# The last head of a tile's division moved from VectorE to GpSimd, between two graph-attention layers

## What was changed

The division of the last head of each tile in layer 1 goes from VectorE (one instruction that multiplies and adds) to GpSimd, as two instructions with a wait between them. GpSimd does that for tiles 0 to 4 before its first store of q, and from there on one tile's division ahead of each store; the stores of the last four tiles follow. The exponential waits for GpSimd's part as well as for VectorE's. A semaphore elsewhere (`ends_ready`) is given up for the new one.

```diff
                 def exp_hidden(t, k):
                     act.wait_ge(LS[0]["h_ready"], t + 1)
-                    gate(LS[0]["u_ready"], t + 1)
+                    act.wait_ge(last_head, 2 * t + 2)
+                    gate(LS[0]["u_ready"], t + 2)
...
-                for t in range(NT):
+                def scatter(t):
                     pool.wait_ge(s["qk_copied"], 2 + (WT if l == 0 else 0) + t + 1)
                     nc.gpsimd.indirect_dma_start(
                         qfill[l], bass.IndirectOffsetOnAxis(ap=start_at[0:TN, t:t + 1], axis=0),
                         qk_node[0:TN, t, 0:R * H], None).then_inc(s["q_scattered"], 16)
+
+                def divide_last_head(t):
+                    u = node_sum(0, t)[:, HM - 1, :]
+                    nc.gpsimd.tensor_scalar(u, u, small[0:TN, c_z][:, (t + 1) * HM - 1:(t + 1) * HM], None, ALU.mult
+                                            ).then_inc(last_head, 1)
+                    pool.wait_ge(last_head, 2 * t + 1)
+                    nc.gpsimd.tensor_tensor(u, u, brow[0:TN, (HM - 1) * (D // HM):], ALU.add).then_inc(last_head, 1)
+
+                if l == 1:
+                    pool.wait_ge(LS[0]["u_ready"], 1)
+                for t in range(NT):
+                    if l == 1:
+                        divide_last_head(t)
+                        if t >= 4:
+                            scatter(t - 4)
+                    else:
+                        scatter(t)
+                for t in range(NT - 4, NT) if l == 1 else ():
+                    scatter(t)
...
-            nc.vector.tensor_copy(tile_end[0:1, 0:NT - 1], St[0:1, 1:NT]).then_inc(ends_ready, 1)
-            dve.wait_ge(ends_ready, 1)
+            link(nc.vector.tensor_copy(tile_end[0:1, 0:NT - 1], St[0:1, 1:NT]))
...
                     def divide(t, add):
-                        for h in range(H):
+                        for h in range(H - 1):
...
                     dve.sem_inc(s["h_ready"], 2)
+                    dve.sem_inc(s["u_ready"], 1)
                     divide(0, brow[0:TN, :]).then_inc(s["u_ready"], 1)
```

More of the change, by code:

```diff
@@ L312, in rgat_kernel @@
             ("cnt_ready", "etab_src", "etab_stored", "steps_ready", "ev_gathered", "rows_ready", "turned", "lanes_ready"))
-        ends_ready, tiles_stored, tiles_ready = (sem(n) for n in ("ends_ready", "tiles_stored", "tiles_ready"))
+        last_head, tiles_stored, tiles_ready = (sem(n) for n in ("last_head", "tiles_stored", "tiles_ready"))
         start_ready, cursor_ready, sort_step, sort_moved = (sem(n) for n in
```

## The computation

```
def rgat_conv(x, W, q, k, b, src, dst, etype, heads, out_ch, n_nodes):
    xr = jnp.einsum('nd,rdf->rnf', x, W)
    oi = xr[etype, dst]
    oj = xr[etype, src]
    alpha = jax.nn.leaky_relu(oi @ q + oj @ k, NEG_SLOPE)
    m = jax.ops.segment_max(alpha, dst, num_segments=n_nodes)
    e = jnp.exp(alpha - m[dst])
    z = jax.ops.segment_sum(e, dst, num_segments=n_nodes)
    a = e / (z[dst] + EPS)
    msg = (a[:, :, None] * oj.reshape(-1, heads, out_ch)).reshape(-1, heads * out_ch)
    return jax.ops.segment_sum(msg, dst, num_segments=n_nodes) + b
h = jax.nn.elu(rgat_conv(x, W1, q1, k1, b1, src, dst, edge_type, HEADS1, OUT1, n))
out = rgat_conv(h, W2, q2, k2, b2, src, dst, edge_type, HEADS2, OUT2, n)
x = _layernorm(x + out)
```

## Where the time went without the edit

| | |
|---|---|
| median of 3 runs | 3020.32 us |
| profiled execution, its own time | 3023.55 us |
| its span | 3021.9 us |
| mean granted TensorE clock | 0.966 of full speed |
| PE busy | 2714.5 us (90%) |
| ScalarE (ACT) busy | 1129.4 us (37%) |
| VectorE (DVE) busy | 1044.2 us (35%) |
| GpSimd (POOL) busy | 1731.3 us (57%) |
| the stage between the layers | about 1576 to 1657 us of the span |

### Profiler output for the unedited kernel

The page is one execution under the profiler, slowest core; times in us unless marked ns, Lnnn a source line. Parts: engine busy times, 40 slices in busy tenths (PEclk is TensorE's granted clock), DMA queues, the critical chain, the costliest instruction groups (busy, mean ns, idle before and its releaser), DMA issues.

```text
span 3021.9 us, 44927 instructions
## 1 busy us (share of the span) xinstructions
PE 2714.5 (90%) x10749; PEld 1771.2 (59%) x10749; DVE 1044.2 (35%) x2056; ACT 1129.4 (37%) x3158; POOL 1731.3 (57%) x1798
## 2 busy tenths in 40 slices
PE   8879898999989999999978879899999899999998
PEld 7745454555558888888876545555555444444444
DVE  8320401122167777777776000000001222222222
ACT  2311100011138878788866001010101454554544
POOL 1356766666336656566544666666660666666665
PEclk9989989999999999999999989999999999999999
DMA  7532232222248888888863321222122888888887
GB/s 238 166 83 48 53 99 73 63 78 73 78 135 262 267 259 267 259 262 267 257 187 104 96 77 52 74 62 56 49 59 62 274 279 281 277 278 289 285 290 236
DMA packets 163296, 503.02 MB, mean 166 GB/s; under 512 B 59466, under 2 KB 59873, under 8 KB 162713
## 3 DMA queue, kind: packets, MB, share of 16 engines
q0 software_dynamic: 99824, 354.55, 38.2%
q1 hardware_dynamic: 54987, 143.82, 15.0%
q10 hardware_dynamic: 8396, 3.49, 0.5%
HBM read 414.42 MB, written 87.24 MB: 166 GB/s over the span
## 4 chain that ended last, share of the span: by engine, by line
PE 73%; another core or an unknown queue 12%; issue 7%; DVE 3%; DMA 2%; ACT 2%; ACTq 0%; POOL 0%; DVEq 0%; SPq 0%; POOLq 0%
PE banks L661 29%; PE banks L770 20%; PE banks L793 9%; PE banks L789 9%; PE banks L557 2%; DMA ring<-xr_table,row_idx 1%; PE banks L519 1%; PE banks L573 1%; DVE ring L1214 1%; ACT ring L927 1%; PE banks L544 1%; DVE big L1512 1%; PE banks L682 1%; ACT work L955 0%
## 5 line engine op out<-in xcount | busy, mean ns | idle before, releaser
L661 PE MATMUL banks<-work 128*125 128x384 f32 x3600 | 1240.6, 504 | 110.8 <-ACT ring L927 82.6
L1172 POOL DMA_INDIRECT ring<-xr_table,row_idx x880 | 839.3, 954 | 556.7 <-PE banks L770 187.5
L661 PEld LDWEIGHTS banks<-work 128*125 128x125 f32 x3600 | 692.8, 194 | 630.5 <-ACT ring L927 106.9
L1150 POOL DMA_INDIRECT big<-k_table,row_idx x830 | 800.9, 965 | 418.8 <-issue 233.6
L770 PE MATMUL banks<-ring,work 128*125 128x193 f32 x3520 | 636.2, 334 | 67.5 <-issue 41.1
L770 PEld LDWEIGHTS banks<-ring,work 128*125 128x125 f32 x3520 | 569.2, 188 | 134.6 <-issue 93.7
L955 ACT ACTIVATE work<-work,wE 128x125 f32<-128x125 f32 x1760 | 554.5, 390 | 148.0 <-PE banks L770 109.4
L927 ACT COPY ring<-banks 125x384 f32<-125x384 f32 x300 | 140.0, 481 | 1242.6 <-remote 563.2
L1512 DVE TENSOR_TENSOR big<-big,banks 125x772 f32 x440 | 421.7, 958 | 178.3 <-PE banks L770 141.4
L789 PE MATMUL banks<-ring,work 128*125 128x384 f32 x880 | 366.3, 498 | 41.8 <-issue 28.3
L793 PE MATMUL banks<-ring,work 128*125 128x386 f32 x880 | 370.0, 502 | 14.9 <-issue 14.8
(11 more groups left out here) (226 smaller groups left out, 999.9 us busy)
## 6 DMA issues: line engine op xcount, KB each, us to landing
xr_table<-ring SPq DMA_DIRECT2D x75, 337.8 KB
xr_table<-ring SPq DMA_DIRECT2D x75, 336.9 KB
x_turned<-work SPq DMA_DIRECT2D x40, 375.0 KB, 2.8
work<-x_turned SPq DMA_DIRECT2D x40, 375.0 KB
ring<-xr_table,row_idx POOLq DMA_INDIRECT x880
work<-in_L_gnn_W SPq DMA_DIRECT2D x36, 384.0 KB, 7.8
big<-k_table,row_idx POOLq DMA_INDIRECT x830
out<-work SPq DMA_DIRECT2D x25, 336.0 KB
```

Of the source, the lines that this page charges most:

```text
L661: last = pe.matmul(bank[u % DBANKS][0:TN, 0:n_cols], xT_slot(k, TN)[:, c, :], w_cols(r, first, n_cols)[:, c, :], start=(c == 0), stop=(c = ...
L1150: nc.gpsimd.indirect_dma_start(k_at(l, st), None, ktab[l], bass.IndirectOffsetOnAxis(ap=row_idx[:, st:st + 1], axis=0)).then_inc(s["k_gath ...
L1172: nc.gpsimd.indirect_dma_start(ring[:, st % GS, 0:ROWW[l]], None, xrtab[l], bass.IndirectOffsetOnAxis(ap=row_idx[:, st:st + 1], axis=0)).t ...
```

## Forecast, written ahead of the run

The stage between the layers was taken as bound, behind its start, by a loop of ScalarE's exponential, VectorE's joining and TensorE's work. 3020.3 - 1 (start) + 2 (wait and clashes) gave about 3021.5 us, between 3015.5 and 3031.

## On the chip

Change in run time: +0.45%.

The kernel became slower: 3034.41 us against 3019.91 us (medians of 16 runs each), a ratio of 1.0045 with a 95% interval of 1.0032 to 1.0058, or 14.5 us. The granted TensorE clock is 0.966 of full speed in both profiled executions.

A forecast was written before the change was run, and what follows sets the result against it.

The forecast's parts named there:

- VectorE's division was off the path except at the start: Stage between the layers: the division does not stand between exponential and joining, so shortening it there buys next to nothing.
- 1.0 us at the start: Stage's start: nine divisions take about 3.0 us where twelve took 4.04, saving 1.0 us if GpSimd's first heads come in time.
- some 1.0 to 1.3 us with the wait just fits, and it runs ahead of ScalarE: GpSimd's two instructions a tile fit the 1.6 us its store leaves of 2.85, so most tiles are in time.
- another operation's 0.297 us: GpSimd's nearest operation, over 125 columns; scaled to 192 columns it gave an estimated 0.46 us for a one-input instruction.
- The clash with VectorE: Stage between the layers: some clashes of GpSimd with VectorE seemed likely; with ScalarE's added wait they cost 2 us.
- ScalarE's extra wait: Loop between the layers: ScalarE has one more wait a tile; with the VectorE clashes it was given 2 us.
- The slower end that was named: VectorE's two-input instructions and GpSimd's hold each other up: 3.25 us a tile, 10 us over 25 tiles; slower 0.14.

## Review

### Why the prediction was wrong

**The outcome.** No change was forecast, 3021.5 us (the terms add up to 3021.3) with a range up to 3031, and 3034.41 came. The main cause: GpSimd cannot divide and store at the stage's pace, since VectorE's joining holds it up, and the exponential of every tile from tile 5 on waits for GpSimd. Tiles pass every 3.59 us in place of 2.85. From the exponential of tile 5 (the sixth), the first tile whose division stands behind a store in GpSimd's queue, to that of tile 24 the kernel lost 14.51 us; the stage grew by 14.95 us and the kernel by 14.5. With the joining's second input read from PSUM, the multiply fell from 1.51 us to 0.78 and the kernel was 2.0 us over the kernel before, within the uncertainty.

**Right: VectorE's division was off the path except at the start.** With VectorE's fourth head left out and nothing given to GpSimd, the kernel gained 1.3 us, within its uncertainty, where 0.35 us in each of 25 tiles would have made 8.75, which is outside it.

**Right in size, lost in the change: 1.0 us at the start.** With VectorE's fourth head left out and GpSimd given nothing, the first joining started 0.9 us earlier. In the changed kernel GpSimd's multiplies and adds ran beside VectorE's nine divisions, which took 4.16 us in place of 3.06, and the first joining came no earlier, 4.90 us behind the start of the bias instruction against 4.67.

**The step that failed: "some 1.0 to 1.3 us with the wait just fits, and it runs ahead of ScalarE".** Three things were off.

- The multiply was sized by scaling another operation's 0.297 us to 0.46. Undisturbed it takes 0.77, and with the 0.53 us add and the gap between them 1.39 us in place of 1.0 to 1.3. With the store and its gaps a tile takes 2.86 us, already the whole 2.85.
- The clash with VectorE was put, together with ScalarE's extra wait, at 2 us for the stage. It was some 0.75 us in nearly every tile: the multiply took 1.51 us, not 0.77.
- Running ahead needs a lead, and there was none to speak of. GpSimd finished the first five tiles by 1585.3 us, then sat 6.25 us until the first q was copied, since the division of tile 5 stands behind the first store; the add for tile 5 ended at 1594.58, 0.1 us before its exponential. With the division eight tiles ahead of the store GpSimd was no quicker, 3.51 us a tile, but the lead covered it: 2.4 us over the kernel before, within uncertainty.

**The slower end that was named.** The prediction gave 14% to a slower kernel and priced it at 3030 us, by VectorE and GpSimd holding each other up. That mechanism was the right one, but it was priced on VectorE: three divisions, the joining and GpSimd's two instructions, 3.25 us a tile. The engine that filled up was GpSimd, because it waits out the joining's 0.96 us and has its store besides: 1.24 + 1.52 + 0.52 us and 0.3 us of gaps make 3.59.

The Trainium skill, "SBUF — State Buffer", section "Who interferes with whom", has the port shared by the two engines as an exclusive lock. Its section "SBUF: two separate sides" tells that a VectorE instruction with two SBUF inputs and a GpSimd instruction that reads SBUF contend for it, and that whichever starts first keeps it for its whole length. The traces agree: a multiply that started just behind a joining with two SBUF inputs took 1.51 us and ended 0.63 us after it, one beside a joining with a single SBUF input took 0.78 us.

Two points stay open. How much of the lead of eight tiles another chip or another edge list would leave is not shown; it lasted with 1.3 us to spare in one trace. And the stages of the trials were compared with a trace of the kernel before from another chip, so differences of a microsecond between them are not certain.

### What to carry to other kernels

Before giving GpSimd part of VectorE's elementwise work, add up its whole queue for one tile, with its DMA issues and its gaps, and count each of its SBUF-reading instructions as waiting out a two-SBUF-input instruction of VectorE that is running when it starts (0.75 us for the multiply here). Work that a chain will wait for needs a lead over the queue's own waits: here the same work at nearly the same pace cost 14.5 us with four tiles of lead and nothing measurable with eight. And work that comes off an engine with idle time in the stage is worth only what stands on the chain, here 1.3 us, within the uncertainty, where the division that was left out would have made 8.75.

### What the runs showed of the hardware that was not expected

- GpSimd's one-input multiply by a per-partition scalar over 192 columns takes 0.77 us undisturbed, its two-input add 0.52.
- An indirect store issued on GpSimd can be held up as well. With the division eight tiles ahead, ten stores started while a joining ran: seven took 1.74 to 2.02 us and ended 1.10 to 1.12 us behind it, three took 1.20 to 1.24 us, and two of those made the joining longer instead (1.03 and 1.00 us in place of 0.96).
- It goes both ways: VectorE's divisions took 0.41 us each (mean) without GpSimd's arithmetic in the stage and 0.55 with it, and a joining that met GpSimd's add took 1.31 us in place of 0.96.
